# Banded attention: one engine copies all four heads' rows of maxima, where two engines shared them

**Profiler page.** One profiled execution on the slowest core, in us unless ns is written; L12 is line 12 of the kernel. 1 busy time (PEld: TensorE's weight loads), 2 busy tenths in 40 slices (PEclk: granted clock), 3 DMA queues, 4 the chain that ended last, 5 costly groups with the idle time before them and its releaser, 6 DMA issues.

```text
span 1255.1 us, 24164 instructions
## 1 busy us (share of the span) xinstructions
PE 844.5 (67%) x6104; PEld 625.4 (50%) x6105; DVE 660.0 (53%) x2564; ACT 466.3 (37%) x1133; POOL 703.5 (56%) x764
## 2 busy tenths in 40 slices
PE   5882556666666616899999999987255666667650
PEld 4671443343333415777777777766144433334330
DVE  4358942222222227888888888884784222222221
ACT  2220332222222224767667676673032222222220
POOL 1010038888888854666666666662003888888871
PEclk9975779989999967999999999997577999998995
DMA  8912015555555561000000000001701555555557
GB/s 339 270 60 82 1 43 88 85 88 86 88 89 89 85 134 43 2 1 2 2 2 2 2 2 2 2 1 58 286 0 43 86 87 86 88 89 89 86 77 217
DMA packets 64454, 93.60 MB, mean 75 GB/s; under 512 B 10784, under 2 KB 58144, under 8 KB 63776
## 3 DMA queue, kind: packets, MB, share of 16 engines
q0 software_dynamic: 33024, 47.93, 23.4%
q1 hardware_dynamic: 30640, 43.14, 10.3%
q10 hardware_dynamic: 720, 1.65, 0.4%
HBM read 54.27 MB, written 38.42 MB: 74 GB/s over the span
## 4 chain that ended last, share of the span: by engine, by line
PE 22%; DVE 15%; DMA 14%; issue 7%; POOL 2%; SPq 1%; DVEq 1%; ACT 1%; POOLq 0%; ACTq 0%
DMA acc<-yo,sidx 13%; DVE ps L1362 4%; PE ps L1187 4%; PE ps L1157 3%; PE ps L1172 3%; PE ps L1116 2%; POOL xg L881 1%; PE ps L1131 1%; DVE top L1362 1%; PE ps L1120 1%; PE ps L1125 1%; DVE low1h L792 1%; PE ps L539 1%; DVE hh L839 1%; PE ps L1127 1%
## 5 line engine op out<-in xcount | busy, mean ns | idle before, releaser
L891 POOL DMA_INDIRECT acc<-yo,sidx x172 | 273.4, 1589 | 58.5 <-issue 46.6
L881 POOL DMA_INDIRECT xg<-table,gidx x172 | 169.4, 985 | 221.5 <-DVE gidx L832 170.6
L1362 DVE CUSTOM_DVE_ANT_0 ps<-ps,cst 128x256 f32<-128x256 f32 x512 | 206.1, 451 | 49.5 <-PE ps L1157 46.8
L1453 POOL TENSOR_SCALAR_AFFINE_SELECT expd<-expd 128x512 f32<-128x512 f32 x256 | 158.0, 635 | 105.1 <-ACT expd L1305 100.5
L590 PE MATMUL ps<-ident,xg 128*128 128x128 f32 x344 | 78.0, 310 | 186.0 <-DMA xg<-table,gidx 185.0
L845 DVE COPY sidx<-idx 128x1 uint32 (+1 forms) x172 | 26.4, 154 | 317.8 <-DMA acc<-yo,sidx 317.8
L648 ACT ACTIVATE xgT<-ps 128x256 f32<-128x256 f32 x172 | 66.1, 384 | 300.4 <-PE ps L590 300.4
L1305 ACT ACTIVATE expd<-ps 128x512 f32<-128x512 f32 x256 | 147.9, 603 | 75.7 <-PE ps L1172 74.6
L599 PE MATMUL ps<-wgu_sb,xgT 128*128 x688 | 163.7, 362 | 12.2 <-issue 1.3
L590 PEld LDWEIGHTS ps<-ident,xg 128*128 128x128 f32 x344 | 36.8, 146 | 253.6 <-DMA xg<-table,gidx 186.8
L599 PEld LDWEIGHTS ps<-wgu_sb,xgT 128*128 128x128 f32 x688 | 112.4, 197 | 51.3 <-issue 51.3
(11 more groups left out here) (208 smaller groups left out, 1620.7 us busy)
## 6 DMA issues: line engine op xcount, KB each, us to landing
wgu_sb<-wgu SPq DMA_DIRECT2D x2, 6144.0 KB, 21.1
acc<-zeros SPq DMA_DIRECT2D x2, 2176.0 KB, 25.5
table<-xn SPq DMA_DIRECT2D x8, 512.0 KB, 2.9
acc<-x_res SPq DMA_DIRECT2D x2, 2048.0 KB, 8.9
x_res<-acc SPq DMA_DIRECT2D x8, 512.0 KB, 6.6
xnT<-acc SPq DMA_DIRECT2D x16, 256.0 KB, 6.7
wd_sb<-wd SPq DMA_DIRECT2D x1, 3072.0 KB, 32.6
xg<-table,gidx POOLq DMA_INDIRECT x172, 2.9
```

Source lines behind the costliest of these rows:

```text
L881: eng.indirect_dma_start(out=xg[:, b.u, :], out_offset=None, in_=table, in_offset=bass.IndirectOffsetOnAxis(ap=gidx[:, b.u:b.u + 1], axis=0))\
L891: eng.indirect_dma_start(out=F.accs[b.u % NACC], out_offset=bass.IndirectOffsetOnAxis(ap=sidx[:, b.u:b.u + 1], axis=0), in_=yo[:, b.u, :], ...
L1362: eng.tensor_tensor_reduce(out=scores, in0=scores, in1=cc(f"mask{at.slot}"), scale=1.0, scalar=-BIG, op0=ALU.add, op1=ALU.max, accum_out=t ...
L1453: eng.affine_select(out=e, in_=e, compare_op=ALU.is_ge, fill=0.0, base=0, pattern=[[0, 4], [-sign, P]], channel_multiplier=sign).then_inc( ...
```

**Old kernel.**

- median of 3 runs: 1254.59 us (1253.57 to 1257.29)
- the profiled execution's own time: 1256.56 us
- its span: 1255.1 us
- busy share of the span: PE, DVE, ACT, POOL: 67%, 53%, 37%, 56%
- 640 to 680 us, busy PE, DVE, ACT, POOL: 37.39, 33.48, 26.88, 26.04 us of 40
- granted TensorE clock there: 1.00

**Reference program.**

```python
x = x + attn_a(layernorm(x))          # full attention over the channels
x = x + ffn(layernorm(x))             # 32 experts, top 8
x = x + attn_b(layernorm(x))          # banded attention, 32 heads of 8, window 128
x = x + ffn(layernorm(x))
# attn_b, per batch (2), block of 128 queries (8) and head:
scores = q @ k_of_this_and_the_last_block.T / sqrt(8)       # 128 x 256, masked to the band
out = softmax(scores) @ v;  return out @ Wo.T
```

**Change tried.** ScalarE copies the rows of all four heads (r = 0 to 3) and its last copy releases the PSUM bank. VectorE copies none. The semaphore `maxima_placed`, which told TensorE that ScalarE's two were done, goes, with its two waits and the helpers `maxima_before` and `small_order` that placed one of them.

```diff
             def heads_apart(at, half):
-                _, ins = put_maxima(eng, at, half, (0, 1), lambda dst, src: eng.activation(dst, src, ACT.Copy))
-                ins.then_inc(V.apart, 1)
+                p, ins = put_maxima(eng, at, half, range(4), lambda dst, src: eng.activation(dst, src, ACT.Copy))
+                ins.then_inc(V.read[p.bank], 1)
...
 # VectorE's read()
-                if name in ("k0", "k1", "q0", "q1", "v", "att"):
+                if name in ("k0", "k1", "q0", "q1", "m0", "m1", "v", "att"):
                     return
...
-                if name[0] == "m":
-                    _, ins = put_maxima(eng, at, int(name[1]), (2, 3), lambda dst, src: eng.tensor_copy(dst, src))
-                    ins.then_inc(done, 1)
-                elif name == "out":
+                if name == "out":
...
 # TensorE's small() and second_scores()
                 wait_past(eng, V.read[p.bank], p.turn)
-                if m := maxima_before(p):
-                    eng.wait_ge(V.apart, m[0] * 2 + m[1] + 1)
...
                     half = u // (UNITS // 2)
-                    eng.wait_ge(V.apart, at.t * 2 + half + 1)
                     was_read(at, f"m{half}")
```

More of the change, by code:

```diff
@@ L1021, in __init__ @@
                 self.split = s("split")
-                self.apart = s("maxima_placed")
                 self.st, self.ex, self.mask, self.pv = s("st"), s("ex"), s("mask"), s("pv")
@@ L1073, in put_maxima @@
             return p, ins
[L1075 to L1081, removed]
         def apart_at(u, at):
```

**Predicted.** TensorE leads each 22.48 us tile, waiting for copied maxima; 0.3 us behind m0 plus 0.65 us at m1, times 16 tiles, about 15 us, less 2 us, gives 1267.5 us, between 1256 and 1279 us; slower 0.82.

**Effect.** New time over old: 1.0142, so slower.

The changed kernel takes 1272.94 us (median of 4 runs, 1272.40 to 1277.12) against 1255.57 us before: 17.4 us more, a ratio of 1.0142 (95% interval 1.0127 to 1.0157).

A forecast was written before the change was run, and what follows sets the result against it.

The forecast's parts named there:

- The late end behind m1: Second half's maxima (m1): four serial ScalarE copies end at 645.99 us, 0.65 us later, with TensorE already waiting before the value product.
- The late end behind m0: First half's maxima (m0): four serial ScalarE copies end 0.79 us later, just ahead of the next tile's first product.
- What comes back behind m0: From m0 to next m1: VectorE gets 1.40 us back but idles first; maxima and top rows end about 0.3 us later.
- VectorE's freed 1.40 us: VectorE's copy time at m0, freed in its nearly gapless stretch to m1; score products starting 0.79 us later make it idle first.
- The exponentials: "may add a little": ScalarE's exponentials shift by 1.17 us from the added copies and may add a little; no size given.
- The sum: Per tile 0.3 + 0.65 = 0.95 us, times 16 tiles about 15 us, less 2 us for first and last tiles: 1267.5 us.
- The other side: VectorE's 1.40 us at m0 returns in full, less 0.65 us at m1: 0.75 us a tile, 1242.6 us; faster 0.10.

**Why the direction was right and the loss was larger than forecast.**

**The main cause.** The change replaced two pairs of copies that ran side by side by four in a row on ScalarE, and TensorE stands still until the last one ends. Before, the slower pair took 1.40 us; the four take 2.38 us. In each steady tile TensorE reaches the value product 0.72 us later after m1 (it waits 1.68 us for the copies instead of 0.95 us) and the next tile's second score product 0.77 us later after m0. With m1's copies alone moved to ScalarE the kernel took 12.9 us more, with m0's alone 6.6 us more, and the whole change 17.4 us; between the first m product and the last these are 10.7, 6.5 and 17.5 us. A tile went from 22.48 to 23.80 us, and the attention holds 16.

**The late end behind m1: right.** The forecast was 0.65 us a tile, measured 0.72 us. With two idle copies added to ScalarE and the real ones left shared, this stretch kept its 13.78 us, measured from the end of m1 to the end of m0, so it is the end of the copies and not ScalarE's load that costs here. The small difference: the copies started as early after m1 as before (1.71 us) and took the 2.34 us put in, but with some 0.01 us between two of them, and the value product started 0.14 us behind the last copy instead of 0.10 us.

**The late end behind m0: right in itself.** It was forecast at 0.79 us, and the second score product behind the copies, with which TensorE goes on, started 0.77 us later.

**What comes back behind m0: the step that failed.** The forecast for m0 to m1 was 0.3 us more. It followed VectorE alone, from that late product to m1: its maxima and top rows were to end 0.3 us later. The maxima did: they ended 0.33 us later (8.04 against 7.71 us after m0). But the same late product also starts ScalarE's exponentials, GpSimd's masks behind them and TensorE's later products, and these kept the whole delay: the exponential of that product started 4.71 us after m0 instead of 3.90 us, the last mask ended at 9.10 us instead of 8.28 us, and TensorE's last product ahead of m1 started at 8.77 us instead of 7.95 us. Two of these ways reach m1. The second top-row instruction on VectorE ran until the last mask had ended, 0.56 us instead of 0.19 us, so the top rows ended 0.6 us later and m1 came 9.20 us after m0. TensorE's own way was only little shorter: in the one steady tile where the second top-row instruction was not held back, m1 still came 9.12 us after m0. The stretch from m0 to m1 thus grew by 0.60 us, twice the forecast.

**VectorE's freed 1.40 us returned nothing there.** The forecast counted four pairs of maxima between the end of TensorE's wait and the top rows. Three have products that come behind that wait; the two ahead of them were ready, and the freed VectorE did them early and then idled 1.44 us until TensorE, itself late, delivered the next. Before, VectorE reached that same pair 0.76 us after its product had ended, which is why a product 0.8 us late moved these maxima by only 0.19 us (from 5.34 to 5.53 us after m0). With VectorE given 1.93 us of idle additions behind m0, more than was freed, its maxima ended nearly 0.2 us later still, and the changed kernel's tile stayed the same (23.79 against 23.80 us).

**The exponentials: "may add a little".** ScalarE's load is a second cause of the same delay. With the copies' end as before, two idle copies on ScalarE cost 10.5 us in all, 0.54 us a tile, which all lies behind m0: the exponential of that product started 4.71 us after m0 there too, now because ScalarE was still busy, and two products waited 0.26 and 0.31 us for exponentials. In the changed kernel the two causes fall together instead of adding up: the product comes 0.77 us later and its exponential 0.81 us. Moving 0.42 us of other ScalarE work out of this stretch brought the last mask 0.31 us forward, m0 to m1 down by 0.1 and 0.3 us in turn, and the kernel to 1268.87 us.

**The sum.** Forecast: 0.95 us a tile, 12 to 13 us after the ends were taken off, 1267.5 us. Measured: 1.32 us a tile and 17.4 us, 1272.94 us. Most of the missing 0.37 us a tile is the 0.30 us behind m0. The ends of the attention, where TensorE waits for VectorE, did gain, 0.91 us at the last m0 to m1.

**The other side**, that VectorE's 1.40 us shortens the stretch in full and the kernel drops to 1242.6 us, fell with the same traces: the stretch grew by 0.60 us, and VectorE idled 1.44 us in it.

The Trainium skill, page "PSUM — Partial Sum Buffer", section "PSUM bank collisions raise a hardware error", says that two engines may use one PSUM bank at the same time if they stay in different groups of 32 partitions. The trace before agrees: ScalarE's copies of two heads (643.65 to 644.82 us) and VectorE's of the other two (643.94 to 645.34 us) ran beside each other out of one bank. The change gave this overlap away.

**What to carry to other kernels.**

Before work is moved from a busy engine to one with room, look at who waits for its end: two engines that copy side by side finish sooner than the freer one alone, and here 17.4 us went that way although VectorE was the busier engine of the two. Then follow the late result on every engine that works from it, not only on the one that was relieved: VectorE lost 0.33 us behind m0, while the masks and TensorE's own products lost 0.8 us. Freed time counts only where the engine has no wait for its producer ahead of it; if its producer is held up by the same move, it comes out as idle time. And check the receiving engine over the few microseconds of the place itself: ScalarE was busy 26.88 us of 40 on average, yet in the stretch behind m0 two copies more cost 0.54 us.

**What was not expected.**

Four copies of 2 x 512 numbers on ScalarE take 2.38 us, 0.58 to 0.60 us from start to start, without any overlap between them. The Trainium skill, page "ScalarE: Activation LUTs", section "What ACT_TABLE_LOAD costs", gives 186 ns and 0.833 ns for each element for an instruction with immediate scale and bias, and says that back-to-back instructions overlap by about 93 ns. By that page an estimate is 4 x 612 - 3 x 93 = 2170 ns; one copy is near the 612 ns (0.588 us, median), but the overlap doesn't show in these rows. It does show for the exponentials of 128 x 512, two of which take 1.10 us at 0.60 us each. What keeps the copies apart was not tried.

The same copy on ScalarE took 0.626 us from SBUF and 0.58 us from PSUM in the kernel with two idle copies.

VectorE's additions of 2 x 608 constants, meant to take 0.7 us, took 0.78 to 1.27 us each (median 1.08 us). 58 of the 64 started while a GpSimd instruction was running, and 56 of these ended 0.64 to 0.66 us behind that instruction's end: they seem to have waited for it, as the top rows do. GpSimd was held up in its turn: the 44 of its masks that started during an addition took 0.98 to 1.20 us, where a mask takes 0.64 us.
